# A Mamba-style scan and transformer stack on one core: one image finished inside the scan, filler products on TensorE, a reordered opening

### What is the reference?

```python
def _L0_conv_ref(x, ...):                 # B=2 images, 32x32 pixels, 64 channels, D_INNER=128, K=4 directions, 16 states
    xi, z = jnp.split(x @ w_in.T, 2, axis=-1);  z = silu(z)
    xc = silu(depthwise_conv3x3(xi) + conv_b)
    xs = [row order, column order, and both reversed]            # 4 directions
    dts, Bs, Cs = jnp.split(einsum('bkdl,kcd->bkcl', xs, x_proj_w), ...)
    delta = softplus(einsum('bkrl,kdr->bkdl', dts, dt_w) + dt_b)
    h = exp(delta * A) * h + delta * x * B;  y = sum_n h * C + D * x      # a scan over 1024 pixels
    y = layer_norm(sum of the 4 directions) * ln_w + ln_b
    return (y * z) @ w_out.T
...
x = x + _L0_conv_ref(_gn(x), ...)         # the scan
x = x + _L1_conv_ref(_gn(x), ...)         # gated spectral recurrence, T=16 steps
t = t + _L2_attn_ref(_ln_t(t), ...)       # linear attention
t = t + _L2_ffn_ref(_ln_t(t), ...)        # top-2 of 8 experts
t = t + _L3_attn_ref(_ln_t(t), ...)       # 4 layers x 8 heads of attention without softmax
t = t + _L3_ffn_ref(_ln_t(t), ...)        # spectral filters, applied as Toeplitz products
```

### Which lines change?

It has four parts. In the opening, ScalarE instead of VectorE normalizes x, the splits go in the order first image, weights, second image, a GpSimd copy (`sel`) waits for the splits, and the work that makes the first `delta` and the first B rows is divided anew between ScalarE and VectorE. The first image's blocks go through the directions in the order 3, 0, 1, 2, so the first block is in row order (no turned access). The first image's output projection, scaling and addition to the residual run as a job in the last block of the scan; after the scan only the upper 64 partitions, the second image, are handled. And `keep_busy` puts products of a constant by a constant, whose results nobody reads, where TensorE is about to wait: seven of 256 columns in the opening, 5, 5, 13, 7 and 7 of 512 columns between the late stages, and up to three of 256 columns in each of the four layers.

```diff
-            b, k = divmod(n, ND)
+            b, k = image_and_way(n)
             return n, b, k, i
+
+        def image_and_way(n):
+
+            b, at = divmod(n, ND)
+            return b, (at + 3 * (b == 0)) % ND
...
+        JOB_BEFORE[NS * (BLOCKS - 1) + 4] = ("proj", 0)
...
+            pool.wait_ge(sig("x_low"), 2)
...
-                    pool.tensor_tensor(y_first, y_first, z_gate[:, 0, :], MUL).then_inc(sig("first_gated"), 1)
+                    pool.tensor_tensor(y_first, y_first, z_gate[:, 0, :], MUL).then_inc(sig("first_steps"), 1)
+                elif (n, i) == (BLOCKS - 1, 6):
+                    pool.wait_ge(sig("proj_copied"), 1)
+                    pool.wait_ge(sig("first_rstd"), 1)
+                    pool.tensor_tensor(squares[0:64], squares[0:64], rstd[0:64], MUL).then_inc(sig("first_steps"), 1)
+                elif (n, i) == (BLOCKS - 1, 8):
+                    pool.wait_ge(sig("first_steps"), 2)
+                    pool.wait_ge(sig("skip_added"), 1)
+                    pool.tensor_tensor(x_res[0:64], x_res[0:64], squares[0:64], ADD).then_inc(sig("first_steps"), 1)
...
-            for b in range(B):
+            link(act.activation(x_norm, x_res[:], ACT.Identity, bias=small[:, 6:7], scale=small[:, 5:6]))
+
+            def x_high(b):
                 own = slice(64 * b, 64 * b + 64)
                 act.activation(pads[b][own, 1:33, 1:33], x_norm[own].rearrange("p (h w) -> p h w", h=H),
                                ACT.Copy).then_inc(sig("x_high"), 1)
+
+            x_high(0)
             act.wait_ge(*after("taps_ready"))
             act.activation(front_hl[:, 0, :], w_front, ACT.Copy).then_inc(sig("front_high"), 1)
+            x_high(1)
...
-            for step in ("z", "exp", "one_plus", "log", "rest"):
-                soft(0, step)
+            bias = par_sb[:, image_and_way(0)[1], 16:17]
+            act.wait_ge(sig("z_done"), 1)
+            act.activation(ta, banks(BANK["z", 0]), ACT.Abs, bias=bias).then_inc(sig("abs_ready"), 1)
+            soft(0, "exp")
+            act.activation(tz, banks(BANK["z", 0]), ACT.Relu, bias=bias).then_inc(sig("relu_ready"), 1)
+            soft(0, "log")
+            soft(0, "rest")
             rows_round(0)
...
+                if n == 0:
+                    act.wait_ge(sig("rows_ready"), 1)
+                    act.activation(c_raw(0)[64:128], ps[64:128, BANK["rows", 0], :], ACT.Copy).then_inc(sig("rows_rounded"), 1)
+                    return
...
+                    act.wait_ge(sig("extra_done"), 5)
+                    act.activation(squares[0:64], banks(BANK["proj", 0])[0:64], ACT.Copy).then_inc(sig("proj_copied"), 1)
...
-            dve.tensor_scalar(x_norm, x_res[:], small[:, 20:21], small[:, 5:6], SUB, MUL).then_inc(sig("gn_out"), 1)
-            for b in range(B):
+            dve.scalar_tensor_tensor(small[:, 6:7], small[:, 20:21], -1.0, small[:, 5:6],
+                                     MUL, MUL).then_inc(sig("gn_out"), 1)
+
+            def x_low(b):
                 own, other = slice(64 * b, 64 * b + 64), slice(64 * (1 - b), 64 * (1 - b) + 64)
                 dve.wait_ge(sig("x_high"), b + 1)
                 dve.tensor_tensor(pads[b][other, 1:33, 1:33], x_norm[own].rearrange("p (h w) -> p h w", h=H),
                                   pads[b][own, 1:33, 1:33].bitcast(F32), SUB).then_inc(sig("x_low"), 1)
+
+            x_low(0)
             dve.wait_ge(sig("front_high"), 1)
             dve.tensor_tensor(front_hl[:, 1, :], w_front, front_hl[:, 0, :].bitcast(F32), SUB).then_inc(sig("front_low"), 1)
+            x_low(1)
...
+            dve.wait_ge(sig("rows_done"), 1)
+            link(dve.tensor_copy(high(rows_high[0:64]), ps[0:64, BANK["rows", 0], :]))
+            dve.scalar_tensor_tensor(b_rows[:, 0, :], rows_high[0:64], con("low")[0:64], ps[0:64, BANK["rows", 0], :],
+                                     MUL, ADD).then_inc(sig("rows_ready"), 1)
             dve.wait_ge(sig("exp_ready"), 1)
+            dve.tensor_scalar(tw, te, 1.0, None, ADD).then_inc(sig("w_ready"), 1)
             dve.wait_ge(sig("relu_ready"), 1)
             dve.tensor_tensor(tz, tz, te, ADD).then_inc(sig("relu_added"), 1)
             dve.wait_ge(sig("relu_added"), 1)
-            dve.wait_ge(sig("log_ready"), 1)
             dve.wait_ge(sig("rest_ready"), 1)
             dve.tensor_tensor(tz, tz, tw, ADD).then_inc(sig("rest_added"), 1)
             dve.wait_ge(sig("rest_added"), 1)
-            dve.tensor_tensor(lines(delta[:, 0, :], 0), scan_order(tz, 0), scan_order(ta, 0),
-                              ADD).then_inc(sig("delta_ready"), 1)
-            dve.wait_ge(sig("rows_rounded"), 1)
-            dve.scalar_tensor_tensor(b_rows[:, 0, :], rows_high[0:64], con("low")[0:64], ps[0:64, BANK["rows", 0], :],
-                                     MUL, ADD).then_inc(sig("rows_ready"), 1)
+            dve.wait_ge(sig("log_ready"), 1)
+            dve.tensor_tensor(delta[:, 0, :], tz, ta, ADD).then_inc(sig("delta_ready"), 1)
             dve.wait_ge(sig("delta_ready"), 1)
-            dve.tensor_tensor(lines(u_in[:, 0, :], 0), lines(delta[:, 0, :], 0),
-                              scan_order(xc[:, 0, :], 0), MUL).then_inc(sig("u_ready"), 1)
+            dve.tensor_tensor(u_in[:, 0, :], delta[:, 0, :], xc[:, 0, :], MUL).then_inc(sig("u_ready"), 1)
...
-            dve.wait_ge(sig("first_rstd"), 1)
-            dve.wait_ge(sig("skip_added"), 1)
+            dve.wait_ge(sig("first_steps"), 3)
             for h in range(2):
                 dve.wait_ge(sig("y_rstd"), h + 1)
                 dve.wait_ge(sig("l0_half"), h + 1)
-                link(dve.tensor_tensor(half(scaled_out, h), ps[:, OUT_AT + h, :], half(rstd, h), MUL))
-                link(dve.tensor_tensor(half(x_res[:], h), half(x_res[:], h), half(scaled_out, h), ADD))
+                own = half(scaled_out, h)[64:128]
+                link(dve.tensor_tensor(own, ps[64:128, OUT_AT + h, :], half(rstd, h)[64:128], MUL))
+                link(dve.tensor_tensor(half(x_res[:], h)[64:128], half(x_res[:], h)[64:128], own, ADD))
...
+            def keep_busy(bank, times, cols=HALF):
+
+                for _ in range(times):
+                    pe.matmul(ps[:, bank, 0:cols], ident, cst[:, 0:cols], start=True, stop=True)
...
+            keep_busy(5, 7, 256)
...
+                elif kind == "proj":
+                    pe.wait_ge(sig("first_steps"), 1)
+                    for h in range(2):
+                        mm = pe.matmul(ps[0:64, bank + h, :], w_out_w[:], half(y_first, h), start=True, stop=True)
+                    mm.then_inc(sig("extra_done"), 1)
...
             spread_b(0)
+            pe.wait_ge(sig("rows_rounded"), 1)
             spread_b(1)
...
-            pe.wait_ge(sig("scanned"), UNITS - 1)
-            pe.wait_ge(sig("first_gated"), 1)
-            for h in range(2):
-                project_out(0, h, y_first)
...
                 mm.then_inc(sig("m_summed"), 1)
+            keep_busy(5, 5)
             pe.wait_ge(sig("dve_recurred"), 1)
...
+            keep_busy(4, 5)
             pe.wait_ge(sig("normed"), 1)
...
+            keep_busy(0, 13)
             pe.wait_ge(sig("normed"), 3)
...
+            keep_busy(3, 7)
             pe.wait_ge(sig("normed"), 4)
...
                 mm.then_inc(sig("t_done"), 1)
+                keep_busy(0, 1, 256)
                 pe.wait_ge(sig("t_out"), l + 1)
                 t_pairs = t_sb.rearrange("p (b h e) -> p b h e", b=B, h=4)
                 for h in range(4):
                     mm = pe.matmul(ps[:, 4, 0:P].rearrange("p (b e) -> p b e", b=B), q_sb[:, l, h, :],
                                    t_pairs[:, :, h, :], start=(h == 0), stop=(h == 3))
                 mm.then_inc(sig("s_done"), 1)
+                keep_busy(0, 1, 256)
                 pe.wait_ge(sig("is_ready"), l + 1)
                 if l < LAYERS - 1:
                     pe.matmul(ps[:, 5, 0:P], g_sb, is_sb, start=True, stop=True).then_inc(sig("gs_done"), 1)
...
                     pe.matmul(ps[:, 7, 0:P], is_sb, u_sb, start=True, stop=True).then_inc(sig("g_done"), 1)
+                    keep_busy(0, 1, 256)
...
+            keep_busy(6, 7)
             pe.wait_ge(sig("normed"), 5)
```

More of the change, by code:

```diff
@@ L301, in program @@
         FREED = {"z": "relu_ready", "b": "scanned", "rows": "rows_rounded", "gate": "z_ready", "spec": "spec_out",
-                 "skip": "skip_copied", "var": "var_logged"}
+                 "skip": "skip_copied", "var": "var_logged", "proj": "proj_copied"}
         SERVED = {u - 3: turn for u, turn in JOB_BEFORE.items() if u > 2}
@@ L593, in soft_sum @@
                     wait(pool, sig("decayed"), NS * (n - 1))
-                    k = n % ND
+                    k = image_and_way(n)[1]
                     pool.tensor_tensor(lines(delta[:, n % 2, :], k), scan_order(tz, k), scan_order(ta, k),
@@ L736, in rows_round @@
                 wait(act, sig("rows_ready"), n)
-                if n:
-                    wait(act, sig("c_rows_out"), 32 * n)
```

(33 more changed lines are left out.)

### Where does the old version spend its time?

One profiled execution on the slowest core, in us unless ns is written; L12 is line 12 of the kernel. 1 busy time (PEld: TensorE's weight loads), 2 busy tenths in 40 slices (PEclk: granted clock), 3 DMA queues, 4 the chain that ended last, 5 costly groups with the idle time before them and its releaser, 6 DMA issues. The chain is left out here.

```text
span 837.1 us, 6603 instructions
## 1 busy us (share of the span) xinstructions
PE 656.1 (78%) x2268; PEld 333.3 (40%) x2268; DVE 624.1 (75%) x603; ACT 348.3 (42%) x379; POOL 423.9 (51%) x231
## 2 busy tenths in 40 slices
PE   2878878788787877888777677666575769999997
PEld 2442222222222322222222222244324557777775
DVE  5298999999999899999999849755693154443432
ACT  3485465374653744646435126123003223332331
POOL 5039979999899899999987510000051000000000
PEclk9989899999999999999999887889596579999999
DMA  5043543545443535435454342210730000000000
GB/s 163 3 151 131 169 156 138 185 142 167 163 140 128 177 140 187 155 126 176 154 177 166 109 169 107 69 41 0 271 131 0 1 0 1 1 1 0 0 0 26
DMA packets 27229, 88.36 MB, mean 106 GB/s; under 512 B 3637, under 2 KB 4375, under 8 KB 26463
## 3 DMA queue, kind: packets, MB, share of 16 engines
q1 hardware_dynamic: 27200, 88.01, 30.3%
HBM read 86.87 MB, written 1.13 MB: 105 GB/s over the span
## 5 line engine op out<-in xcount | busy, mean ns | idle before, releaser
L578 POOL TENSOR_TENSOR area<-area 128x1024 f32<-128x1024 f32 x127 | 298.8, 2368 | 75.6 <-DVE area L1091 54.6
L1091 DVE TENSOR_TENSOR_SCAN area<-area,ps 128x1024 f32<-128x1024 f32 x128 | 289.4, 2274 | 0.0
L1374 PE MATMUL ps<-area,cst 128*128 128x512 f32 x512 | 258.8, 630 | 1.5 <-POOL area L578 1.1
L757 ACT ACTIVATE area<-area,floors,par_sb 128x1024 f32<-128x1024 f32 x128 | 158.1, 1239 | 177.3 <-DVE area L1091 174.9
L1084 DVE TENSOR_TENSOR ps<-ps,area 128x1024 f32<-128x1024 f32 x128 | 154.3, 1211 | 7.7 <-PE ps L1353 7.2
L1374 PEld LDWEIGHTS ps<-area,cst 128*128 128x128 f32 x512 | 89.2, 192 | 109.4 <-issue 101.9
L1353 PE MATMUL ps<-stack,sel 32*128 32x512 f32 x256 | 64.7, 503 | 68.2 <-DVE area L1091 64.0
L1626 PE MATMUL ps<-stack,sel 128*128 128x512 f32 (+1 forms) x576 | 116.5, 363 | 0.4 <-DVE sel L1275 0.4
L1626 PEld LDWEIGHTS ps<-stack,sel 128*128 128x128 f32 x576 | 97.2, 191 | 19.6 <-issue 1.2
L438 DVE COPY area<-ps 64x1024 f32<-64x1024 f32 x32 | 39.3, 1227 | 73.8 <-PE ps L1642 41.4
L1353 PEld LDWEIGHTS ps<-stack,sel 32*128 32x128 f32 x256 | 23.9, 184 | 160.8 <-DVE area L1091 135.9
(11 more groups left out here) (285 smaller groups left out, 650.0 us busy)
## 6 DMA issues: line engine op xcount, KB each, us to landing
area<-c_rows SPq DMA_DIRECT2D x128, 512.0 KB, 3.7
area<-phi_scaled SPq DMA_DIRECT2D x1, 4104.0 KB, 25.3
area<-in_m_phi_dram SPq DMA_DIRECT2D x4, 1024.0 KB, 8.5
area<-phi_scaled SPq DMA_DIRECT2D x1, 4096.0 KB, 15.0
area<-in_q_t_dram SPq DMA_DIRECT2D x1, 1024.0 KB, 14.0
area<-in_dft_dram SPq DMA_DIRECT2D x1, 784.0 KB
area<-in_m_u_dram SPq DMA_DIRECT2D x1, 768.0 KB, 6.1
area<-in_conv_w_dram SPq DMA_DIRECT2D x1, 576.0 KB, 6.6
```

What stands on the lines that cost most here:

```text
L578: pool.tensor_tensor(scan_order(prod[:, u % PRODS, :], k), lines(state[:, u % STATES, :], k), lines(c_sb[:, u % COPIES, :], k), MUL).then_ ...
L757: act.activation(decay[:, u % DECAYS, :], delta[:, n % 2, :], ACT.Exp, bias=floors[:, k, i:i + 1], scale=par_sb[:, k, i:i + 1]).then_inc(s ...
L1091: dve.tensor_tensor_scan(state[:, u % STATES, :], decay[:, u % DECAYS, :], drive_pair(u), 0.0, MUL, ADD).then_inc(sig("scanned"), 1)
L1374: mm = pe.matmul(ps[:, 6 + h, :], con("center"), half(prod[:, u % PRODS, :], h), start=False, stop=(u % (UNITS // 2) == UNITS // 2 - 1), s ...
```

### How long did it take before?

| what | value |
| --- | --- |
| time, median of 3 runs | 838.02 us (837.76 to 838.28) |
| the profiled execution's own time | 838.86 us |
| its span | 837.1 us |
| PE busy (matmuls) | 656.1 us (78%) |
| DVE busy (VectorE) | 624.1 us (75%) |
| ACT busy (ScalarE) | 348.3 us (42%) |
| POOL busy (GpSimd) | 423.9 us (51%) |
| mean granted TensorE clock | 0.924 of full speed |

### Faster or slower?

Run time went down by 2.9%.

The kernel after takes 814.26 us (median of 4 runs, 812.53 to 816.64) beside 838.15 us of the kernel before (4 runs, 837.76 to 839.49). The ratio is 0.9714, 95% interval 0.9687 to 0.9742: 2.9% faster, some 24 us. The profiled executions have spans of 837.1 and 810.7 us, 26.4 us apart; the one of after is the fastest of its four. Those four differ by 4.1 us, and the mean granted clock goes with the time: 0.972 in the fastest, 0.964 in the slowest.

What follows compares the result with a forecast made beforehand. The prediction held that the chain of waits passes through what changes in all three stretches, with VectorE setting the scan's pace and TensorE's clock mattering after it. Gains of 8 + 1 + 18 = 27 us gave 811 us, range 803 to 823.

Steps and rivals of the forecast that it cites:

- 8 us for the opening: Before the first scan: earlier convolution, fillers, row order, new division of work and less stalling together save about 8 us.
- 1 us for the scan and its end: During the scan VectorE sets the pace and the extra job costs almost nothing; at its end about 1 us is saved.
- 18 us for the late part: After the scan, TensorE at full clock in place of 1.2 GHz, less delay by fillers, saves about 18 us.
- 3.2 us for the earlier start of the convolution: Opening: ScalarE normalizes in about 1.1 us, second image's split goes behind the weights; convolution starts about 3.2 us earlier.
- 1 us for the clock: Opening: the fillers before the convolution cut its 11.08 us by about 1 us.
- 2.5 us for row order and the new division of work: Opening: turned addition from 2.10 to about 1.2 us, `u_in` likewise, new division a little more; about 2.5 us together.
- 1 us for less stalling among the first units: Opening: less stalling among the first units may add 1 us of gain.
- freed of one projection: End of the scan: TensorE has one projection less to do, saving about 1 us.
- 8 to 9 us less 1.5 for the fillers' own delay: Four layers: full clock saves 8 to 9 us; fillers between the layers delay some real products, about 1.5 us.
- The rival: Fillers run at 1.2 GHz, delay every layer and eat the opening's gain: about 841 us; slower by over 0.2% given 0.02.
- the products at the beginnings of the other stages: Recurrence's output, attention, experts and Toeplitz stage: at full clock their first products take 9 to 10 us less.
- the sixteen products behind the layers: After the four layers: sixteen TensorE products, 3.49 us before, save 2 us at full clock.

### Why was the prediction right, and where two errors cancelled?

Predicted were 811 us, a gain of 27; measured are 814.26 us, and 26.4 us between the two profiled executions. The sum was right to within 1 us of the profiled gain and to within 3 us of the gain in the medians (23.9 us; the profiled execution of the kernel after is the fastest of its four), but only one of its three terms was: 8 us for the opening (8.3 measured), 1 us for the scan and its end (6.3), 18 us for the late part (11.8).

**What made the kernel faster.** Three things, none of which dominates. Fillers on TensorE keep its clock at 2.4 GHz in most of the stages behind the scan (in the layers wholly, where it was 0.66 without them): 11.8 us between the traces, and with these fillers alone taken out the kernel took 825.36 us, 11.1 more. Behind the scan the kernel before and the one without late fillers need 193 us up to the Toeplitz products, and the four profiled executions with these fillers 181.9 to 184.8. The opening reaches the first scan at 39.08 us in place of 47.35: 8.3 us. And at the scan's end TensorE no longer holds back sums that are ready: 6.9 us, of which 5.9 came back in whole time when in the kernel before the projection was moved behind the sums and nothing else was changed (833.09 beside 838.99 us).

**The opening: right in size.** The prediction gave 3.2 us for the earlier start of the convolution; 3.0 came. The split of the weights that it waits for was done 4.0 us earlier (at 14.19 in place of 18.20 us). About 0.5 of these are not the change's, as the constants landed earlier (TensorE's first product starts at 6.57 in place of 7.05 us), and 1.0 us was lost again, because TensorE was still in its fillers.

The 3.03 us of VectorE's normalization, which the prediction took for its own cost, were in part GpSimd's: it ran beside GpSimd's multiplication of the weights (8.81 to 11.42 us). In the trace of a variant with the opening of the kernel before, it came ahead of that multiplication and took 0.81 us, but the splits behind it then took longer beside GpSimd (5.82 us for x in place of 2.95), and the convolution started only 0.8 us earlier. How the gain divides between ScalarE's normalization, the order of the splits and the GpSimd copy moved behind them was not tested.

The prediction gave 1 us for the clock; the convolution became 2.0 us shorter, less the 1.0 us that the fillers held it back. With the seven opening fillers taken out it took 11.35 in place of 9.09 us but started 1.0 us sooner behind the split, so they are worth 1.3 us (0.1 in an execution in which they ran at half clock throughout). The Trainium skill, "TensorE: Matmul & The Clock Gate", Part 1, says that "the default state is throttled, and activity releases the throttle"; this trace agrees, since in the kernel before, after 7.52 idle us, the first eleven products of the convolution stand 0.43 us apart and the later ones 0.24.

The prediction gave 2.5 us for row order and the new division of work; 3.2 came (17.9 us from convolution to first scan before, 14.7 after). With the turned direction put first again this stretch was 3.0 us longer, so the new division of work alone is worth 0.3 us. A third of the 3.0 us is TensorE's row products (2.06 against 1.06 us), which the prediction left out; in the kernel before nothing waited for them, as they ended at 34.63 us and VectorE came to their result at 42.38. It also gave 1 us for less stalling among the first units; none came, as the lead is 8.3 us at the first scan and at the fourth. The Trainium skill, "SBUF — State Buffer", "Door 1: The DMA port swizzle", notes that each access that crosses to a new 16-byte line pays a penalty; a turned access here steps over 32 float32 values, and the traces agree with 2.10 against 1.22 us on VectorE.

**The scan's end: the step that failed.** The prediction said "at its end TensorE is freed of one projection, about 1 us". It priced the instructions that left and not the place in which they stood. They stood in front of a queue: in TensorE's program the projection waited for the scan of the last unit but one, and behind it stood the sums of five units, three of which GpSimd had finished by 474.7 us, before that wait ended at 475.61. Seen from TensorE, the term is the idle 4.21 us, plus 3.67 us for a projection whose four records take 1.7 us at full clock (0.43 us each; behind the idle time they ran at half), less the 1.32 us for which TensorE waits here in the kernel after: 6.6 of the 6.9 us. The first square came 12.4 us after the last scan's start before, and 5.4 after. With the wait and the projection put behind the sums in the kernel before, and no work removed, it came 5.4 us after too, and the whole took 833.09 us beside 838.99. The sign that was overlooked is an idle gap on an engine just ahead of a long unbroken run of it: work had been there, and the order kept it back. Within the scan 0.6 us were lost, where the prediction had none (428.7 us from first to last scan, 428.1 before and in the variant without the job).

**The late part: right mechanism, mis-sized.** The prediction said that the waits of TensorE cost it the clock and that fillers give it back. For the layers it expected 8 to 9 us less 1.5 for the fillers' own delay; 6.7 us net came, all four layers at 1.17 us for their eight products. The rival, that the fillers themselves would run at half clock and hold up real work, did not occur here, where no real product is seen to wait for one; in the opening it did, for 1.0 us. The size failed in two other places.

For the products at the beginnings of the other stages it expected 9 to 10 us; 4.7 came. Ahead of the recurrence's output (5.60 to 3.70 us) and in the attention (1.2 us together) the fillers did what was expected. Ahead of the experts they did nothing in this execution, though 13 of them ran for 11.3 us: they ended 2.37 us before the experts' products, the clock was at 0.50 when these began, and they took as long as before (5.6 us). With 15 fillers and a gap of 0.66 us they took 3.1 us in an execution that was alike up to there. But the length of the gap doesn't decide alone: behind the same 2.37 us the eight turns took 1.09, 1.09 and 1.34 us in three variants with the same fillers, in place of 1.97, while the attention's eight products, 3.67 us in the kernel after, took 5.3 to 5.4 there. The prediction had counted on full clock wherever a filler stands; fillers that end 2 us ahead of their work give it in some executions and not in others, and only a group that reached up to the work is seen to give it at every one of its stages, in one execution.

For the sixteen products behind the layers it expected 2 us: they became 1.4 us shorter (3.48 to 2.05), but VectorE was splitting the Toeplitz filters until 645.98 us, so that the lead grew by only 0.35 us.

So the total was right because a term that was 5 us too small met one that was 6 us too large, and that is luck. The range (803 to 823) did not need it: with either error alone the forecast would have been about 806 or 817 us.

### What carries over to other kernels?

Before moving or removing a piece of work, look at what stands behind it in the same engine's program: a wait in front of ready work holds all of that work back. Here moving it behind that work gave 5.9 us. Where an engine waits in a chain of short hand-offs, filler products can pay for themselves on TensorE, but check in the trace that each group ends close to the work that it serves and that the clock is 1.00 when that work begins; a group that ends 2 us early can be worth nothing, and one that runs past the moment at which the work is ready holds it back. One profiled execution is not enough to judge this, as the clock behind the same gap differs from one to the next. A product made shorter is worth only the distance to the next thing that ends at the same point.

### What was not expected of the hardware?

- The first stretch of a profile can show a clock that was not there: the window from 12 to 24 us of the kernel before reads 1.00, while the first eleven products of its convolution, from 18.25 us on, stand 0.43 us apart and the later ones 0.24. There the time between products tells the clock, not the column.
- In the kernel after, a VectorE operation on 128x64 elements took 1.48 us, where the same one took 0.20 before:

```profile
15.51 1.91 POOL L571 CAST sel<-cst 128x2048 fp32r<-128x2048 f32 x1 [4.39 <-DVE stack L1070]
...
15.99 1.48 DVE L1082 TENSOR_SCALAR par_sb<-par_sb 128x64 f32<-128x64 f32 x1 [0.32 <-ACT par_sb L724]
```

It ends at 17.47 us, just behind GpSimd's copy, at 17.42. The Trainium skill, "SBUF — State Buffer", "SBUF: two separate sides", says that VectorE and GpSimd share a port pair as an exclusive lock, held for the whole instruction; the two ends agree with it. It cost nothing here. In the variant with the turned direction first the same thing did cost: a VectorE operation on one value for each partition, on which ScalarE's normalization waits, came 0.30 us behind the start of GpSimd's multiplication and ended just behind it, after 2.32 us. In the kernel after it came 0.02 us ahead of that multiplication and took 0.16 us.

```profile
8.30 2.61 POOL L566 TENSOR_TENSOR area<-area 128x1152 f32<-128x1152 f32 x1 [5.44 <-DMA area<-in_conv_w_dram]
...
8.60 2.32 DVE L1064 SCALAR_TENSOR_TENSOR small<-small 128x1 f32<-128x1 f32 x1 [0.66 <-ACT small L706]
```

The variant with the first image behind the scan shows it as well (2.40 us), and these two start the convolution at 16.27 and 16.48 us in place of 15.22. None of this was tested by itself. The change put the copy of `sel` behind the splits; before, it ran beside VectorE's two splits of x, which took 2.95 us together there and 1.22 each after. The weights' split ran beside another GpSimd operation before (15.34 to 17.82 us) and took 2.11 us, 1.63 after.
- With fillers the kernel's time varies more: 812.5 to 816.6 us at clocks of 0.972 to 0.964, and 809.5 to 818.6 us in the variant with the turned direction first, while the kernel before stayed within 837.2 and 840.9 us in all its runs. Two places are seen to vary between profiled executions with the same code there: the opening, by the collision above, and the clock in the late stages (the attention's eight products 3.67 or 5.3 us).
